# Latents from the second group on, and the contexts of batches 2 and 3, transposed by VectorE out of block loads instead of by TensorE

**Profiler page.** The page is one execution under the profiler, slowest core; times in us unless marked ns, Lnnn a source line. Parts: engine busy times, 40 slices in busy tenths (PEclk is TensorE's granted clock), DMA queues, the critical chain, the costliest instruction groups (busy, mean ns, idle before and its releaser), DMA issues.

```text
span 150.8 us, 2753 instructions
## 1 busy us (share of the span) xinstructions
PE 142.9 (95%) x936; PEld 129.0 (86%) x936; DVE 96.4 (64%) x231; ACT 66.7 (44%) x125; POOL 57.0 (38%) x67
## 2 busy tenths in 40 slices
PE   7798899999999999999999999999999999999960
PEld 7684599999888899998888999999888999988960
DVE  1878877857895795877399975885294614131524
ACT  5559699977451108654121068441330264620000
POOL 1238999999819804311055113318001100000101
PEclk9999999999999999999999999999999999999996
DMA  5999998965133511442364201014201010000102
GB/s 159 318 338 371 345 372 312 198 127 152 38 137 106 179 70 70 139 139 92 123 210 123 88 21 49 0 70 138 71 0 70 14 60 0 2 0 4 70 0 70
DMA packets 17297, 18.26 MB, mean 121 GB/s; under 512 B 2053, under 2 KB 11781, under 8 KB 17285
## 3 DMA queue, kind: packets, MB, share of 16 engines
q1 hardware_dynamic: 16756, 17.59, 35.5%
q0 software_dynamic: 528, 0.52, 2.2%
HBM read 13.39 MB, written 4.19 MB: 117 GB/s over the span
## 4 chain that ended last, share of the span: by engine, by line
PE 88%; DVE 4%; DMA 3%; SPq 1%; issue 1%; ACT 0%; DVEq 0%
PE down_bank L486 12%; PE down_bank L484 12%; PE down_bank L485 12%; PE up_bank L484 8%; PE up_bank L486 8%; PE up_bank L485 8%; PE down_bank L525 5%; PE lat_bank L485 4%; PE lat_bank L484 4%; PE lat_bank L486 4%; DMA ctx<-in_ctx_dram 3%; PE tok_bank L491 1%; PE ctx_bank L484 1%; PE ctx_bank L485 1%; PE ctx_bank L486 1%; PE latT_bank L662 1%
## 5 line engine op out<-in xcount | busy, mean ns | idle before, releaser
L484 PE MATMUL up_bank<-hT_hi,up_hi 128*128 128x256 f32 x96 | 27.4, 285 | 0.4 <-DVE hT_lo L1025 0.4
L484 PE MATMUL down_bank<-down_hi,act_hi 128*128 128x512 f32 (+1 forms) x72 | 27.2, 377 | 0.0
L486 PE MATMUL up_bank<-hT_hi,up_lo 128*128 128x256 f32 x96 | 27.2, 283 | 0.0
L485 PE MATMUL up_bank<-hT_lo,up_hi 128*128 128x256 f32 x96 | 27.1, 283 | 0.0
L486 PE MATMUL down_bank<-down_hi,act_lo 128*128 128x512 f32 (+1 forms) x72 | 26.5, 368 | 0.0
L485 PE MATMUL down_bank<-down_lo,act_hi 128*128 128x512 f32 (+1 forms) x72 | 26.4, 367 | 0.0
L1393 POOL TENSOR_TENSOR rstd_y<-rstd_y,neg_half 128x1 f32<-128x1 f32 x8 | 4.4, 551 | 50.3 <-DVE rstd_y L1036 43.9
L874 ACT ACTIVATE up_bank<-up_bank 128x512 f32<-128x512 f32 x12 | 7.0, 585 | 29.3 <-PE up_bank L486 29.3
L1393 POOL TENSOR_TENSOR rstd_x<-rstd_x,neg_half 128x1 f32<-128x1 f32 x16 | 9.6, 639 | 27.0 <-DVE rstd_x L1036 15.2
L484 PEld LDWEIGHTS up_bank<-hT_hi,up_hi 128*128 128x128 f32 x96 | 18.4, 191 | 1.0 <-DVE hT_lo L1025 0.8
L485 PEld LDWEIGHTS up_bank<-hT_lo,up_hi 128*128 128x128 f32 x96 | 18.4, 191 | 0.2
(11 more groups left out here) (179 smaller groups left out, 332.2 us busy)
## 6 DMA issues: line engine op xcount, KB each, us to landing
xs<-in_x_dram SPq DMA_DIRECT2D x8, 256.0 KB, 3.6
ctx<-in_ctx_dram SPq DMA_DIRECT2D x8, 256.0 KB, 2.8
raw<-in_L_ffn_up_w_dram SPq DMA_DIRECT2D x4, 512.0 KB, 8.3
raw<-in_L_ffn_down_w_dram SPq DMA_DIRECT2D x4, 512.0 KB, 5.2
out_dram<-xs SPq DMA_DIRECT2D x7, 256.0 KB, 2.0
raw<-in_L_ffn_fc_w_dram SPq DMA_DIRECT2D x2, 512.0 KB, 7.7
raw<-in_ctx_dram SPq DMA_DIRECT2D x16, 64.0 KB, 2.4
q_scratch<-raw SPq DMA_DIRECT2D x4, 256.0 KB, 2.1
```

What stands on the lines that cost most here:

```text
L484: pe.matmul(to, a_hi, b_hi, start=begins, stop=False)
L485: pe.matmul(to, a_hi, b_lo, start=False, stop=False)
L486: mm = pe.matmul(to, a_lo, b_hi, start=False, stop=ends)
```

**Timings so far.**

- median of 3 runs: 153.07 us (152.76 to 155.05)
- profiled execution: time, span: 152.55 us, 150.8 us
- TensorE matmul busy: 142.9 us (95%)
- TensorE weight load busy: 129.0 us (86%)
- VectorE busy: 96.4 us (64%)
- ScalarE busy: 66.7 us (44%)
- GpSimd busy: 57.0 us (38%)
- mean granted TensorE clock: 0.992
- DMA: 18.26 MB, mean 121 GB/s

**Reference program.**

```python
# x, ctx: (8, 128, 512); up_w (512, 1024), down_w (1024, 512), fc1_w (512, 256), expert_w (256, 256), fc2_w (256, 512)
x = x + tanh(g_xattn) * attention(ctx, ctx, layernorm(x))        # softmax(q ctx^T * 128**-0.5) ctx
h = layernorm(x)
route = sum(top_k(h @ gate_w, 2))                                 # one weight per token
shared = (relu(h @ up_w) ** 2) @ down_w
routed = ((h @ fc1_w) @ expert_w) * route @ fc2_w
x = x + tanh(g_ffn) * (layernorm(shared + routed) * gamma + beta)
```

**Modification.** Four things change. (1) For g >= 1 the scaled latent is written by ScalarE with its columns block-permuted, sent to a scratch tensor in DRAM, loaded back in blocks, and transposed by VectorE (`turn_lat`); in groups 1 and 2 ScalarE issues these transfers (`write_lat`, `load_lat_blocks`), in the last group SyncE does (`last_lat_blocks`). The latent products of groups 1 to 3 get PSUM banks of their own, and `latent(g, 0)` stands earlier in TensorE's order. (2) The contexts of batches 2 and 3 (n = 1) are loaded in blocks into `y` and transposed by VectorE; the query of n = 1 is written with permuted columns to match. (3) gamma and beta are loaded after fc1's low part is ready. (4) GpSimd's accumulating DMA for fc1 is issued between the two halves of up3's low part. ScalarE's loop over groups 1 and 2 is unrolled.

```diff
@@ SyncE
+            def last_lat_blocks(b):
+                g = GROUPS - 1
+                sp.wait_ge(scaled_ready, nth(g, b))
+                sp.dma_start(lat_scratch[b], lat[:, b, :]).then_inc(lat_written[b], 16)
+                sp.wait_ge(lat_written[b], 16 * g)
+                sp.wait_ge(lat_turned, nth(g, b) - 2 * PAIR)
+                for a in range(BLOCKS):
+                    sp.dma_start(lat_blocks[quarter(a), b, :, :], blocks_of(lat_scratch[b])[a]
+                                 ).then_inc(lat_blocks_loaded[b], 16)
...
             load_piece("down0")
+            for b in range(PAIR):
+                load_ctx_blocks(1, b)
+            for j in range(1, UPS):
+                load_piece(f"down{j}")
+            for b in range(PAIR):
+                load_x(2, b)
+            sp.wait_ge(lo_ready["fc1"], lo_done("fc1"))
             for t, src in ((gamma, ln_gamma), (beta, ln_beta)):
                 sp.dma_start(t[:], src.rearrange("(a d) -> a d", a=1).to_broadcast([P, HID])
                              ).then_inc(affine_loaded, 16)
-            for j in range(1, UPS):
-                load_piece(f"down{j}")
-            for b in range(PAIR):
-                load_x(2, b)
...
             for b in range(PAIR):
                 store(2, b)
+            for b in range(PAIR):
+                last_lat_blocks(b)
@@ TensorE
         def latent_bank(g, b):
-            return (ctx_bank, tok_bank)[b] if is_last(g) else lat_bank
+            return lat_bank if is_first(g) else (tok_bank, latT_bank)[b]
...
                 g, n = 0, 1
                 up(g, 0)
-                transpose_ctx(n, 0)
                 up(g, 1)
-                transpose_ctx(n, 1)
                 up(g, 2)
...
                 scores(n, 0)
                 scores(n, 1)
+                latent(g, 0)
                 up(g, 2)
                 attend(n, 0)
                 up(g, 3)
                 attend(n, 1)
-                latent(g, 0)
-                down(g, 0, 0)
-                down(g, 0, 1)
                 latent(g, 1)
-                transpose_latent(g, 0)
-                down(g, 0, 2)
-                down(g, 0, 3)
-                transpose_latent(g, 1)
+                for j in range(UPS):
+                    down(g, 0, j)
                 routed(g, 0)
...
             g = GROUPS - 1
-            up(g, 0)
-            up(g, 1)
-            up(g, 2)
-            latent(g, 0)
-            up(g, 3)
-            latent(g, 1)
-            transpose_latent(g, 0)
-            down(g, 0, 0)
-            down(g, 0, 1)
-            transpose_latent(g, 1)
-            down(g, 0, 2)
-            down(g, 0, 3)
+            for j in range(UPS):
+                up(g, j)
+                if j < PAIR:
+                    latent(g, j)
+            for j in range(UPS):
+                down(g, 0, j)
             routed(g, 0)
@@ ScalarE
+            def write_lat(g, b):
+                act.wait_ge(scaled_ready, nth(g, b))
+                act.dma_start(lat_scratch[b], lat[:, b, :]).then_inc(lat_written[b], 16)
+
+            def load_lat_blocks(g, b):
+                act.wait_ge(lat_written[b], 16 * g)
+                if g == 1:
+                    act.wait_ge(lo_ready["down3"], lo_done("down3"))
+                else:
+                    act.wait_ge(lat_turned, nth(g, b) - 2 * PAIR)
+                for a in range(BLOCKS):
+                    act.dma_start(lat_blocks[quarter(a), b, :, :], blocks_of(lat_scratch[b])[a]
+                                  ).then_inc(lat_blocks_loaded[b], 16)
...
                 v_hi_part(n, 1)
+                scaled(g, 0)
+                write_lat(g, 0)
                 relu(g, 2)
                 square(g, 2)
+                load_lat_blocks(g, 0)
                 relu(g, 3)
                 square(g, 3)
-                scaled(g, 0)
                 scaled(g, 1)
+                write_lat(g, 1)
                 latT_hi_part(g, 0)
+                load_lat_blocks(g, 1)
+                whole_hT_hi(n, 0)
                 latT_hi_part(g, 1)
-                whole_hT_hi(n, 0)
                 whole_hT_hi(n, 1)
@@ VectorE
+            def turn_lat(g, b):
+                dve.wait_ge(lat_blocks_loaded[b], 16 * BLOCKS * g)
+                if g > 1:
+                    dve.wait_ge(latT_lo_ready, nth(g, b) - PAIR)
+                dve.transpose(latT_whole[:, b, :, :], lat_blocks[:, b, :, :].rearrange("p c (k r) -> p k c r", k=KL)
+                              ).then_inc(lat_turned, 1)
...
                 make_q(n, 0)
-                ctxT_part(n, 0)
+                turn_ctx(n, 0)
                 square_lo_part(g, 0)
                 make_q(n, 1)
-                ctxT_part(n, 1)
+                turn_ctx(n, 1)
                 square_lo_part(g, 1)
...
                 make_probs(n, 0)
+                router_weight(g, 0)
                 make_probs(n, 1)
                 add_attended(n, 0)
                 x1_stats(n, 0)
...
                 make_h(n, 1)
+                turn_lat(g, 0)
                 router_weight(g, 1)
-                for b in range(PAIR):
-                    if n + 1 < GROUPS:
-                        make_q_sent(n + 1, b)
-                        x_var(n + 1, b)
-                    latT_lo_part(g, b)
+                if n + 1 < GROUPS:
+                    make_q_sent(n + 1, 0)
+                    x_var(n + 1, 0)
+                latT_lo_part(g, 0)
+                if n + 1 < GROUPS:
+                    make_q_sent(n + 1, 1)
+                    x_var(n + 1, 1)
                 turn_h(n, 0)
+                turn_lat(g, 1)
                 turn_h(n, 1)
                 whole_hT_lo(n, 0)
+                latT_lo_part(g, 1)
                 whole_hT_lo(n, 1)
@@ GpSimd
-            for j in range(1, UPS):
+            for j in range(1, UPS - 1):
                 split_lo(f"up{j}")
+            split_lo("up3", (0,))
             add_whole("fc1")
+            split_lo("up3", (1,))
```

More of the change, by code:

```diff
@@ L134, in flamingo_block, with ctx_blocks_of @@
         q_sent = raw[:, PIECES.index("down2") % RING, :].rearrange("p (b d) -> p b d", b=PAIR)
+        lat_blocks = raw[:, PIECES.index("down3") % RING, 0:PAIR * LAT].rearrange(
+            "p (b c w) -> p b c w", b=PAIR, c=BLOCKS)
+        latT_whole = raw[:, PIECES.index("down3") % RING, PAIR * LAT:].rearrange("p (b k t) -> p b k t", b=PAIR, k=KL)
+        lat_scratch = nc.dram_tensor("lat_scratch", [PAIR, P, LAT], F32, kind="Internal").ap()
         h_scratch = nc.dram_tensor("h_scratch", [PAIR, P, HID], F32, kind="Internal").ap()
+        ctx_blocks_second = y[:].rearrange("p b (c w) -> p b c w", c=BLOCKS)
+        def ctx_blocks_of(n, b):
+            return ctx_blocks_second[:, b, :, :] if n == 1 else ctx_blocks[:, b, :, :]
         q_scratch = nc.dram_tensor("q_scratch", [PAIR, P, HID], F32, kind="Internal").ap()
@@ L163, in flamingo_block @@
         ctx_blocks_loaded = [sem(f"ctx_blocks_loaded{b}") for b in range(PAIR)]
+        lat_written = [sem(f"lat_written{b}") for b in range(PAIR)]
+        lat_blocks_loaded = [sem(f"lat_blocks_loaded{b}") for b in range(PAIR)]
+        lat_turned = sem("lat_turned")
         h_written = [sem(f"h_written{b}") for b in range(PAIR)]
@@ L365, in load_ctx @@
                     sp.wait_ge(v_lo_ready, nth_split(n, b) - PAIR)
-                    if n == PAIR:
-                        sp.wait_ge(ctxT_made, nth(n, b) - PAIR)
                 sp.dma_start(ctx[:, b, :], ctx_in[PAIR * n + b]).then_inc(ctx_loaded[b], 16)
@@ L373, in load_ctx_blocks @@
                     sp.wait_ge(lo_ready["up3"], lo_done("up3"))
-                else:
+                if n > 1:
                     sp.wait_ge(ctxT_ready, nth(n, b) - PAIR)
                 for a in range(BLOCKS):
-                    sp.dma_start(ctx_blocks[quarter(a), b, :, :], blocks_of(ctx_in[PAIR * n + b])[a]
+                    sp.dma_start(ctx_blocks_of(n, b)[quarter(a)], blocks_of(ctx_in[PAIR * n + b])[a]
                                  ).then_inc(ctx_blocks_loaded[b], 16)
@@ L434, in _ @@
             load_piece("down0")
-            for t, src in ((gamma, ln_gamma), (beta, ln_beta)):
-                sp.dma_start(t[:], src.rearrange("(a d) -> a d", a=1).to_broadcast([P, HID])
-                             ).then_inc(affine_loaded, 16)
+            for b in range(PAIR):
+                load_ctx_blocks(1, b)
             for j in range(1, UPS):
@@ L441, in _ @@
                 load_x(2, b)
+            sp.wait_ge(lo_ready["fc1"], lo_done("fc1"))
+            for t, src in ((gamma, ln_gamma), (beta, ln_beta)):
+                sp.dma_start(t[:], src.rearrange("(a d) -> a d", a=1).to_broadcast([P, HID])
+                             ).then_inc(affine_loaded, 16)
             for b in range(PAIR):
@@ L501, in transpose_ctx @@
                 pe.wait_ge(ctx_loaded[b], 16 * (n + 1))
[L503 to L506, removed]
                 transposed(turned_ctx_bank(n, b), ctx[:, b, :], ctxT_made)
@@ L644, in latent @@
```

(89 more changed lines are left out.)

**Estimate beforehand.** TensorE was taken to bound the kernel from first up to last down product. Transposes taken out, 0.88 and 1.4 us, sum to 2.3 us; with 0.2 us of stalls, 153.07 - 2.3 + 0.2 gives 151.0 us, range 150.0 to 152.9.

**Effect.** Faster: a run takes 0.67% less time than it did.

| | before | after |
|---|---|---|
| median of 22 runs | 152.63 us | 151.94 us |
| lowest to highest | 152.01 to 155.05 us | 150.66 to 156.08 us |
| ratio, 95% interval | | 0.9933 [0.9915, 0.9952] |
| profiled execution: time, span | 152.55 us, 150.8 us | 150.66 us, 148.8 us |
| TensorE matmul busy | 142.9 us | 141.0 us |

The kernel became 0.7% faster, about 1.0 us, where 2.1 us were forecast (151.0 against 153.07). The ratio leaves the most disturbed runs out, so it is a little lower than the quotient of the medians. The runs also lie much further apart than before.

A forecast was written before the change was run, and what follows sets the result against it.

The forecast's parts named there:

- TensorE bounds the kernel, so what leaves its stream shortens the time: First up product to last down product: matmuls fill groups 1 to 3, so removed work saves time if transfers land beforehand.
- The sizes of the parts taken out: TensorE's stream: eight first-group context transposes, 0.88 us, and six latent transposes at about 0.23 us, 1.4 us; sum 2.3 us.
- The latents' trip through DRAM is covered, with 0.2 us of stalls: Latents stand about 14 and over 12 us ahead of their routed products; write and load take about 2.1 us each.
- the tightest place: Group 1, VectorE's work before the first latent's low part: about 0.2 us to spare, 0.2 us of stalls allowed.
- In the first group the accumulation moves ahead by about as much as TensorE arrives earlier: First group: fc1's accumulation, before at 25.7 us plus 6.4 us to landing, moves ahead about as much as TensorE.
- The strongest way to end slower: First group or group 1: VectorE waits for late block loads, delaying 2 to 3 us; about 156.5 us, chance 0.06.

**Why the direction was right and the gain came out at half its size.**

**The main cause of the outcome.** Fourteen transposes leave TensorE's stream, worth 2.3 us, but about half of it is given back in the first group: the new loads of the contexts in blocks, together with the weight loads behind them, hold up the DMA that accumulates fc1's low part, and TensorE's first latent product waits for that. It is not that more bytes are in the way than before: the change took as many out (gamma and beta, 0.5 MB) as it put in. But with the context loads the DMA engines moved 311 GB/s from 12 to 24 us where they had moved 352, so 0.5 MB was still to be moved when fc1's transfer began. That the loads are the cause is shown by a run: with a single 512 KB weight load moved behind that transfer (by which two loads of x also went out 2.1 us earlier), the kernel took 150.47 us against 152.68 before (ratio 0.9853 [0.9816, 0.9890]) instead of 0.9933; the transfer landed in 6.0 us instead of 7.9, and the wait was gone. A smaller part, 0.28 us in the traces, is a new stall of TensorE on VectorE (below). How long the wait for the transfer is in a typical run of the changed kernel was not seen, only the 0.3 us of its quickest run.

**TensorE bounds the kernel, so what leaves its stream shortens the time: right.** In groups 1 to 3 matmuls cover the stretches before and after, and these became 0.54, 0.31 and 0.44 us shorter, 1.29 us in all. With the contexts of batches 2 and 3 back on TensorE and the rest of the change kept, the kernel took 151.16 us against 152.52, 1.4 us less.

**The sizes of the parts taken out: right.** 0.23 us for each of six latent transposes, 1.4 us: so much was gained in the run that had the contexts back on TensorE. For the eight context transposes 0.88 us: in the first group TensorE's first score product on the new contexts started at 31.89 before and 30.65 after. Since the first up product had started 0.39 us earlier in that execution (18.59 and 18.20), 0.85 us come from the change. That 0.39 us arose ahead of everything that the change touches (early on TensorE waited 0.8 us for a context load in the profiled execution of before, and not at all in that of after); it flatters the comparison of the two traces.

**The latents' trip through DRAM is covered, with 0.2 us of stalls: right in size for the latents, by luck, not in place.** The forecast put the tightest place in group 1, on VectorE. There TensorE lost nothing. In group 2 TensorE lost 0.18 us, because ScalarE makes the first latent's high part only after it has scaled the second latent. VectorE waited 7.0 us in all for latent blocks, up to 3.2 us at a stretch, in time that it had to spare.

**In the first group the accumulation moves ahead by about as much as TensorE arrives earlier: this is the step that failed.** The forecast took the transfer's 6.4 us as a constant and moved only its start. The slack before was small: it landed at 32.1 (25.7 + 6.4), and the first latent product began at 32.70. After, it started at 24.06, took 7.9 us, landed at 31.96, and the product began at 32.05, 0.59 us later than at 31.46, where it would stand if it followed the first score product (30.65) by the 0.81 us of before. Of this, about 0.3 us is the wait for the transfer. The other 0.28 us is a stall that the forecast put at nothing: TensorE now reaches this product before VectorE has written the low part of the third up product's square, which lies in the same bank. It stayed in the run with the late weight load, where the transfer had long landed (the product 1.09 us behind the first score product, VectorE done 0.15 us before it). So in the quickest execution of all the first group, from its first up product to that of group 1, became 0.31 us shorter (34.55 and 34.24) instead of 0.88, and with the late weight load 0.56 us (33.99).

In four traces that differ only in this neighbourhood the time follows the wait: less what lies ahead of the first up product, the profiled executions took 132.14 us with no wait (the late weight load), 132.46 with 0.34 (the changed kernel), 132.99 with 0.86 and 133.84 with 1.85 (the transfer issued one step earlier and one step later). With the contexts moved and the latents left on TensorE the wait was 1.4 us, and the kernel took 153.26 us against 152.52 (ratio 1.0029 [0.9997, 1.0061]), so that this part by itself gains nothing. A typical run of the changed kernel is 1.3 us slower than the profiled one; that it loses this at the same place fits, but no trace of such a run was taken.

**Why an earlier issue does not help.** Issued at 22.78, 24.06 and 25.15 us, the transfer took 9.6, 7.9 and 8.2 us. It goes by GpSimd's queue and the loads by SyncE's; the DMA engines' busy share was 1.13 from 18 to 24 us and 1.09 from 24 to 28 in the changed kernel. The Trainium skill (DMA: Bandwidth & Descriptors, Queues, rings and completion order) says that each DMA engine takes turns between the queues that have work for it, a packet at a time. The traces agree as far as they go: a transfer on the other queue isn't held until the loads are through, nor is it spared, but stretched for as long as they run.

**The strongest way to end slower, late block loads that make VectorE wait in order: seen, but it cost TensorE nothing in these traces.** With the latents left on TensorE, VectorE waited 1.2 us for the context blocks, and TensorE's first score product on them still started on time (30.75). In the run with the late weight load the blocks took as long to land as in the changed kernel, and yet the full gain came. Closer to the forecast's worry is another load: in the three traces with the longest waits for fc1 VectorE also waited 1.0 to 1.2 us for a load of x behind the weights, and wrote the low part of that square 0.4 to 0.5 us later than in the changed kernel's trace. TensorE's wait for fc1's transfer ended later still and hid it. In a run where the transfer lands sooner it could show; no run separates the two.

**What stays open.** Why the runs lie so far apart (150.66 to 156.08 us over 22 runs, against 150.17 to 150.79 over 5 with the late weight load and 150.97 to 151.33 over 6 without the context block loads) is traced to the context part but not to one wait. A part goes together with TensorE's clock: in four of the changed kernel's 22 runs (153.18, 154.57, 155.05 and 156.08 us) its mean granted clock was 0.978 to 0.986, in the other 18 it was 0.992 to 1.000; what lowered it was not traced. Loading the same bytes as whole rows, with the attention of batches 2 and 3 then wrong, took 151.19 us with runs within 0.7 us, although its trace still has the 8.1 us landing; the size of the pieces may bear on the spread. Why the context loads move fewer bytes in the same time than gamma and beta did is open too.

**What to carry to other kernels.**

When transfers are added to a stretch in which the DMA engines are already full, look up every transfer in flight there and the slack between its landing and its first use; the one hurt may have nothing to do with the change. If such a transfer has under a microsecond of slack, do not issue it earlier but take bytes out of its way: postpone the load whose use is furthest off. Look at the rate as well as at the bytes: here 0.5 MB went out and 0.5 MB came in, and the engines still fell behind. And when TensorE is made to arrive earlier, every operand that it meets there must be early enough, not only the new ones. An operand path through DRAM of about 6 us (group 1: second latent scaled by 73.36, its turn began at 79.53) costs TensorE nothing if its product is moved ahead by more, even where VectorE idles for it.

**What the runs showed of the hardware.**

The landing time of an accumulating DMA of 512 KB followed what else was in flight rather than its issue: 6.0 us with one 512 KB load less, 6.4 and 6.8 us without the block loads, 7.9 to 9.6 us with them.

The stretch from 18 to 24 us moved 274 GB/s with the context loads in pieces of 512 bytes and 277 GB/s with them in pieces of 2 KB, and they landed 5.9 and 5.8 us after their issue, with the engines full in both (share 1.13 and 1.07). The Trainium skill (DMA: Bandwidth & Descriptors, Specifications) states 512 bytes as the smallest transfer that runs at line rate; this agrees, as the larger pieces were no faster. With gamma and beta loaded instead, in the kernel before, the same stretch moved 352 GB/s.
